# Full streams of 128 columns in the scatter products of two graph passes

## The diff under test

The products of `hot` with the messages in the tensor pass now write and stream all 128 columns of the window, whatever the group's width. The same is done for the products with `hot_sig` in the gate pass, but not for its slot products. Both buffers become 128 columns wide and are set to zero once, before the first group. So that no stale column is left in either of the two buffers, the comparison that writes `hot` and the ones that write `hot_sig` cover the widest window so far (REACHED, a running maximum of REACHES, which differs from it only in the last group, 82 in place of 28). What VectorE adds to the sums in the tensor pass keeps the group's own width.

```diff
+REACHED = list(itertools.accumulate(REACHES, max))
...
-        hot = s.sb("hot", [P, 2, GROUP_TILES, MOST_REACH])
+        hot = s.sb("hot", [P, 2, GROUP_TILES, WIN])
...
-                            ins = nc.tensor.matmul(sums[:, r, a * WIN:a * WIN + REACHES[q]], prod[:, r, t, :], hot[:, r, t, 0:REACHES[q]],
+                            ins = nc.tensor.matmul(sums[:, r, a * WIN:(a + 1) * WIN], prod[:, r, t, :], hot[:, r, t, :],
                                                    start=(t == 0), stop=(t == GROUP_TILES - 1))
...
-                shape = [P, GROUP_TILES, REACHES[q]]
-                nc.vector.tensor_tensor(hot[:, r, :, 0:REACHES[q]], iota[:, 0:REACHES[q]].unsqueeze(1).broadcast_to(shape),
+
+                shape = [P, GROUP_TILES, REACHED[q]]
+                if q == 0:
+                    dve.wait_ge(emptied, 1)
+                nc.vector.tensor_tensor(hot[:, r, :, 0:REACHED[q]], iota[:, 0:REACHED[q]].unsqueeze(1).broadcast_to(shape),
...
+            nc.vector.memset(hot[:], 0.0).then_inc(emptied, 1)
...
-        hot_sig = s.sb("hot_sig", [P, 2, G, MOST_REACH])
+        hot_sig = s.sb("hot_sig", [P, 2, G, WIN])
...
-                reach = REACHES[HOT_GROUPS + j]
+
+                reach = REACHED[HOT_GROUPS + j]
+                if j == 0:
+                    act.wait_ge(sig_emptied, 1)
                 for t in range(G):
                     ins = nc.scalar.activation(hot_sig[:, r, t, 0:reach], at_ps[:, 0:reach], ACT.Sigmoid, bias=rows[:, h, t, P:P + 1])
...
-                    nc.tensor.matmul(sums[:, r, 0:reach], rows[:, h, t, 0:P], hot_sig[:, r, t, 0:reach],
+                    nc.tensor.matmul(sums[:, r, 0:WIN], rows[:, h, t, 0:P], hot_sig[:, r, t, :],
                                      start=(t == 0), stop=(t == G - 1))
...
+            nc.vector.memset(hot_sig[:], 0.0).then_inc(sig_emptied, 1)
```

More of the change, by code:

```diff
@@ L1110, in tensor_pass @@
             extra["room"].rearrange("p (r t f) -> p r t f", r=2, t=GROUP_TILES)
-        ea0_made, step, dotted = s.sem("ea0_made"), s.sem("step"), s.sem("dotted")
+        ea0_made, step, dotted, emptied = s.sem("ea0_made"), s.sem("step"), s.sem("dotted"), s.sem("hot_emptied")
         hidden_ps, weight_ps = s.ps("hidden", [P, 512]), s.ps("weight", [P, 2, 512])
@@ L1326, in gate_pass @@
         prepared, filled, hot_made, reached, ranked = (s.sem(n) for n in ("prepared", "filled", "hot_made", "reached", "ranked"))
+        sig_emptied = s.sem("sig_emptied")
         at_made, sig_made, operands_made, summed = (s.sem(n) for n in ("at_made", "sig_made", "operands_made", "summed"))
```

## What the kernel has to compute

```python
# layer 0 ("tensor pass")
h = jax.nn.silu(edge_length_embedded @ W_fc1 * (1.0 / math.sqrt(N_BASIS)))
w = h @ W_fc2 * (1.0 / math.sqrt(N_HID))
...
mid0a = w1 * x0s * ea0
...
edge_features = jnp.concatenate([mid0a, mid0b, mid1a.reshape(E, -1), mid1b.reshape(E, -1)], axis=1)
agg = jax.ops.segment_sum(edge_features, edge_dst, num_segments=N)      # 256 features
...
# layer 1 ("gate pass")
att = jax.nn.sigmoid(xs @ W_att[:d] + xd @ W_att[d:] + b_att)
messages = (xs @ W_msg + b_msg) * att
aggregated = jax.ops.segment_sum(messages, dst, num_segments=num_nodes)
```

## Where the time went without the edit

| | us |
|---|---|
| median of 3 runs | 4540.03 |
| lowest and highest | 4525.09, 4560.76 |
| the profiled execution's own time | 4523.99 |
| its span | 4522.1 |
| TensorE busy in the span | 3440.9 (76%) |
| VectorE busy | 2339.9 (52%) |
| GpSimd busy | 2824.7 (62%) |
| ScalarE busy | 1270.1 (28%) |

### One profiled run, no edit

One profiled execution on the slowest core, in us unless ns is written; L12 is line 12 of the kernel. 1 busy time (PEld: TensorE's weight loads), 2 busy tenths in 40 slices (PEclk: granted clock), 3 DMA queues, 4 the chain that ended last, 5 costly groups with the idle time before them and its releaser, 6 DMA issues. The chain is left out here.

```text
span 4522.1 us, 67128 instructions
## 1 busy us (share of the span) xinstructions
PE 3440.9 (76%) x22048; PEld 2373.1 (52%) x22049; DVE 2339.9 (52%) x7488; ACT 1270.1 (28%) x2767; POOL 2824.7 (62%) x2851
## 2 busy tenths in 40 slices
PE   2899898888888788875553454987788868896886
PEld 1788676766666555553332223555455545554444
DVE  5566666667655566656665674225323352324223
ACT  1323333344342444434433232002111031112112
POOL 2656666566553466744774765773777757775775
PEclk8556777678767888986555557999999989998998
DMA  5212626557684344421444457883888748885876
GB/s 179 72 53 59 97 59 97 83 92 101 93 94 110 96 119 112 119 70 36 79 78 92 88 92 186 262 246 106 264 264 260 249 170 264 262 263 183 259 240 185
DMA packets 470576, 659.32 MB, mean 146 GB/s; under 512 B 108665, under 2 KB 335266, under 8 KB 469462
## 3 DMA queue, kind: packets, MB, share of 16 engines
q1 hardware_dynamic: 356438, 377.29, 33.5%
q0 software_dynamic: 113792, 277.69, 23.3%
HBM read 542.27 MB, written 112.46 MB: 145 GB/s over the span
## 5 line engine op out<-in xcount | busy, mean ns | idle before, releaser
L1704 POOL DMA_INDIRECT pass_rows<-table_sage,src_idx x1136 | 1088.2, 958 | 366.5 <-issue 338.5
L1153 POOL DMA_INDIRECT pass_rows<-table_tensor,src_idx x784 | 790.9, 1009 | 511.0 <-PE pass_sums_ps L1232 309.3
L1763 PE MATMUL pass_dense_ps<-x 128*128 128x512 f16 x2352 | 549.3, 386 | 28.4 <-DMA x<-table_sage 27.5
L2641 POOL DMA_INDIRECT sort_rows<-table_sort,slot_idx x392 | 397.0, 1013 | 184.4 <-issue 118.9
L1375 POOL DMA_INDIRECT pass_rows<-table_gate,src_idx x338 | 330.8, 979 | 180.4 <-issue 94.5
L1763 PE MATMUL pass_dense_ps<-rb 128*128 128x512 f16 x2058 | 423.8, 360 | 25.6 <-DMA rb<-table_sage 24.3
L2555 PE MATMUL pass_counts_ps<-rc 128*128 128x512 bf16 (+13 forms) x1064 | 314.9, 428 | 115.7 <-ACT re L2588 80.6
L1763 PEld LDWEIGHTS pass_dense_ps<-x 128*128 128x128 bf16 x2352 | 221.6, 99 | 278.3 <-DMA x<-table_sage 29.2
L1825 DVE TENSOR_TENSOR pass_scaled_sums<-pass_sums_ps,rc 128x54 f32<-128x54 f32 (+18 forms) x340 | 61.0, 221 | 577.0 <-PE pass_sums_ps L1788 557.6
L1788 PE MATMUL pass_sums_ps<-pass_hot,pass_rows 128*128 128x68 bf16 (+18 forms) x5472 | 214.4, 193 | 159.3 <-DMA pass_rows<-table_sage,src_idx 148.1
L1211 PE MATMUL pass_weight_ps<-fc,pass_hidden 100*128 100x128 f32 x1576 | 319.0, 367 | 15.5 <-ACT pass_hidden L1170 14.9
(11 more groups left out here) (377 smaller groups left out, 5984.1 us busy)
## 6 DMA issues: line engine op xcount, KB each, us to landing
rb<-dense SPq DMA_DIRECT2D x98, 512.0 KB
x<-dense SPq DMA_DIRECT2D x196, 256.0 KB
x<-table_sage SPq DMA_DIRECT2D x196, 192.0 KB
dense<-re SPq DMA_DIRECT2D x11, 3136.0 KB, 27.0
rb<-dense SPq DMA_DIRECT2D x98, 296.0 KB
pass_counts<-dense SPq DMA_DIRECT2D x98, 256.0 KB
rb<-table_sage SPq DMA_DIRECT2D x196, 96.0 KB
table_sage<-x SPq DMA_DIRECT2D x24, 768.0 KB
```

The lines of the kernel that those rows point to most:

```text
L1153: nc.gpsimd.indirect_dma_start(rows[:, h, t, :], None, table, bass.IndirectOffsetOnAxis(ap=idx[:, at:at + 1], axis=0)).then_inc(gathered[h ...
L1704: nc.gpsimd.indirect_dma_start(rows[:, h, t, :], None, table, bass.IndirectOffsetOnAxis(ap=idx[:, at:at + 1], axis=0)).then_inc(gathered[h ...
L1763: ins = nc.tensor.matmul(dense_ps[:, a * most_cols + at:a * most_cols + to], table_ring[:, k, from_table:from_table + P], counts_ring[:, k ...
L2641: nc.gpsimd.indirect_dma_start(rows[:, b, j, :], None, table, bass.IndirectOffsetOnAxis(ap=slot_idx[:, at:at + 1], axis=0)).then_inc(gathe ...
```

## On the chip

Faster: a run takes 3.9% less time than it did.

The kernel became faster: 4360.78 us (median of 4 runs, 4355.3 to 4366.77) against 4536.77 us (4 runs, 4525.09 to 4560.76). The ratio is 0.9606, with a 95% interval from 0.9564 to 0.9648. The profiled executions' spans are 4522.1 us before and 4361.2 us after, 161 us apart. The mean granted clock over the span went from 0.795 to 0.861.

What follows compares the result with a forecast made beforehand. The prediction took TensorE's pace to set the end of most tensor-pass groups. A higher clock would give -48, -18 and -29 us, the gate pass would add about 10 us: -85 us, so 4455 us, range 4370 to 4540.

Steps and rivals of the forecast that it cites:

- The clock follows the streamed columns: Tensor pass: TensorE's granted clock rises with streamed columns, read from 0.52 early and 0.86 late; 2.3 us less TensorE per early group.
- Early groups: Tensor pass, first 40 groups: 1.2 us off 6.5 us each, -48 us, GpSimd's four gathers (about 5.0 us) then limiting.
- Later groups: Tensor pass after the first 40 groups: 0.3 us off each, -18 us for the next 60, -29 us for the last 96.
- The price of the added columns: Tensor pass: 0.42 us more per group at the low clock, 0.14 us at the high; gate pass: about 10 us more.
- The other side: Tensor pass: clock doesn't rise, every group pays 0.42 us, kernel takes 4610 us; slower by over 1% given 0.08.

## Afterwards

### Why the prediction was wrong in size and right in kind

Forecast was 4455 us, with a range down to 4370 us; 4360.8 us was measured. The forecast gain was 85 us, the measured one 176 us by the medians and 161 us by the spans of the two profiled executions. Of the 76 us between 85 and 161, 7 us lie in the first 40 groups of the tensor pass, 16 us in the next 60, 37 us in the last 96, and 16 us in the gate pass.

**The main cause.** In the tensor pass TensorE ran at a mean granted clock of 0.70, a mixture of its 1.2 and 2.4 GHz, because its scatter products (the ones that sum messages into their destination nodes) streamed only 4 to 82 columns each. With 128 columns the clock was 0.92, TensorE's busy time in the pass fell from 1135.4 to 858.8 us, and the pass ended 155 us sooner. What shows that the columns did it, and not the form of the products: with the narrow products left as they were, and three useless products of 256 columns added to each group, the clock was 0.96, and the kernel took 4433.1 us against 4515.8 us, ratio 0.9836 (0.9795 to 0.9877). The wider zeroed buffers didn't do it either: with them in place, but 128 columns in the last 96 groups alone, the first 100 groups stayed at 0.63. With the change in the tensor pass alone the kernel took 4360.3 us, as much as with the whole change (4360.8 us).

**The clock follows the streamed columns: right.** It was read from one stretch that was 94% busy at 0.52 with products of few columns, and another that was 81% busy at 0.86 with products of 68. The run with useless columns was 93% busy at 0.95 in the early stretch, and the run with 64 columns in each product held 0.80 over the first 100 groups, between 0.65 before and 0.92 after. The Trainium skill, page "TensorE: Matmul & The Clock Gate", Part 1, says that the default state is throttled and activity releases the throttle. The run with useless columns agrees: added activity alone took the pass from 0.70 to 0.96. The same part of that page of the Trainium skill says that the clock is set by how busy the engine has recently been. The busy share that the profile shows doesn't tell the clock here, since 94% of it came with 0.52.

The width of the scatter products doesn't order the clock by itself. These rows of the kernel before are the two stretches that follow the one at 0.86:

```profile
1168.00:1298.00 130.00, 106.72 (x573) 82.85 (x573) 78.75 (x234) 50.00 (x103) 68.20 (x69) 0.72 0.60 82
1298.00:1434.00 136.00, 114.48 (x572) 94.71 (x569) 78.02 (x242) 54.05 (x106) 65.20 (x64) 0.64 0.80 123
```

The scatter products went on widening here, up to 82 columns, and the clock fell from 0.86 to 0.72 and 0.64. What became fewer were the count products between them: 133, 121 and then 90 instructions in the three stretches, of which 88, 81 and 60 had 512 columns. That fits a clock that follows the columns of all products together. But a slower clock also leaves fewer products in a stretch, and these rows don't separate the two.

**Early groups: right, a little too small.** The prediction took 1.2 us off each of the first 40 groups, 48 us, with GpSimd's gathers (5.0 us per group) as the next limit. That limit by itself would have allowed 1.5 us. It was 55 us: a group went from 6.5 to 5.1 us. GpSimd was then busy for 156.9 us of these 205 us and stood for 47.8 us between gathers without a wait that the profile shows. Of its 61.0 us of waiting for TensorE 0.3 us was left. A faster TensorE can't shorten these groups any further as long as the gathers stay as they are.

**Later groups: the step that failed.** The prediction said 0.3 us for each of the other 156 groups, 18 and 29 us. They gave 34 and 66 us, 0.6 and 0.7 us each. No working stands behind the 0.3 us; the one clock that was read late in the pass was 0.86. That was the best of its stretches: over the last 96 groups the mean was 0.74, and it rose to 0.93. Over the 60 before them it rose from 0.73 to 0.91. With full streams in the last 96 groups alone, those took 596 us in place of 672 us at a clock of 0.93. Nor was there a limit close by that would have stopped the gain at 0.3 us. GpSimd waited 181.4 us for TensorE in the last 96 groups before and 95.2 us after, and ScalarE waited 235.1 us for the count products of one staging buffer before and 166.9 us after. TensorE's pace was in both waits.

**The price of the added columns: counted too high.** The prediction charged 0.14 us per group at the high clock. In the trace after, eight matrix instructions of 128 columns take 1.05 to 1.06 us early in the pass, and eight of 68 took 1.06 us before. (The prediction calls these rows eight products; a float32 product is two instructions, so they are four. Its sixteen per group are right as instructions. It also calls them gated, which only those of the gate pass are.) It also charged 10 us for the gate pass, without a working. That pass took 470 us before, 464 us with full streams, and 466 us where its own products were left narrow, and its clock was already 0.89.

**The other side.** The prediction's 4610 us for a clock that doesn't rise is added up wrongly: 196 groups at 0.42 us are 82 us, which gives 4622 us. The clock rose, so nothing rests on it.

**What was left over.** About 6 us of the difference of the spans lies outside the tensor pass. The rest of the way from 161 to 176 us is in which executions were profiled: the one before (4523.99 us) lies 12.8 us under its median, the one after (4363.13 us) 2.4 us over its own. In the second set of runs, where the kernel before took 4515.8 us, the change in the tensor pass alone gained 155.5 us. So some 20 us of the 176 us come from how the kernel before varies: it spread from 4490.8 to 4560.8 us over the two sets, the changed one from 4355.3 to 4366.8 us. Why was not tried.

### What to carry to other kernels

Where TensorE is busy and its granted clock low, look at how many columns its products stream: here, many loads of weights with a few columns behind each kept it 94% busy at 0.52. Columns that ride in such products were nearly free here, and widening them over zeros was worth more than the work it added, for every other product in the same stretch as well (weight products 366 ns before, 285 ns after). Size the gain from the mean clock of all stretches that the change reaches, not from one of them, and look for the engine that becomes the limit: here the gathers capped the early groups at 5.1 us. In the gate pass, where the clock was high already (0.89), the same change was worth nothing that the runs can show (464 us with it, 466 us without).

### What the runs showed of the hardware

That useless work on the busiest engine can shorten a kernel was expected here, but not that it would bring a higher clock (0.96 over the pass) than the change itself (0.92). Why it does stays open: TensorE also stood idle for less of that pass (133 of 1210 us, against 292 of 1151 us with the change), and the useless columns held ones, the added ones of the change zeros. The clock also rose step by step with the columns: 0.65 with the products' own widths, 0.80 with 64 columns and 0.92 with 128 over the first 100 groups.

The price of float32 matrix instructions with a load of 128 weight columns each hardly depended on their moving columns at the high clock: eight with 10 columns took 0.96 and 1.04 us (narrow products beside useless ones), eight with 68 columns 1.06 us (before, late), and eight with 128 columns 1.05 to 1.06 us (after, early). At the low clock eight with 8 columns took 1.85 us and eight with 128 columns (the weight products, 100 rows) 2.06 us.
